# Cross attention with a sigmoid gate on one core: operands, memory blocks, stores and one gate reordered where the stages meet

**Trace summary.** One profiled execution on the slowest core, in us unless ns is written; L12 is line 12 of the kernel. 1 busy time (PEld: TensorE's weight loads), 2 busy tenths in 40 slices (PEclk: granted clock), 3 DMA queues, 4 the chain that ended last, 5 costly groups with the idle time before them and its releaser, 6 DMA issues.

```text
span 1676.2 us, 21469 instructions
## 1 busy us (share of the span) xinstructions
PE 1596.9 (95%) x6912; PEld 1312.4 (78%) x6912; DVE 1034.3 (62%) x1423; ACT 473.8 (28%) x777; POOL 18.0 (1%) x37
## 2 busy tenths in 40 slices
PE   6898898999999979999999999999999899999998
PEld 5687787888888758887788778887888788888886
DVE  5453658777777654465446664575445577676776
ACT  3222223222222242234222432243223321222221
POOL 0000000000000000000000000000000000000000
PEclk9899999999999989999999999999999999999999
DMA  9879744333333575757494748565555444445542
GB/s 174 189 184 230 167 115 138 101 100 113 118 114 108 130 176 160 176 146 195 136 203 136 180 115 196 148 177 146 165 172 153 142 167 162 175 163 175 175 165 104
DMA packets 188887, 259.32 MB, mean 155 GB/s; under 512 B 15040, under 2 KB 113344, under 8 KB 188608
## 3 DMA queue, kind: packets, MB, share of 16 engines
q1 hardware_dynamic: 188864, 259.06, 56.3%
HBM read 168.82 MB, written 88.08 MB: 153 GB/s over the span
## 4 chain that ended last, share of the span: by engine, by line
issue 99%; POOLq 0%; POOL 0%; DVE 0%; DVEq 0%
POOL rstd L538 0%; POOLq L536 0%; DVE region_f L1168 0%; POOLq L538 0%; DVEq L50 0%; POOL minus_half L534 0%; POOLq L1352 0%
## 5 line engine op out<-in xcount | busy, mean ns | idle before, releaser
L1185 PE MATMUL bank<-region_t,region_l 128*128 128x512 f32 x3072 | 712.7, 393 | 22.6 <-DVE region_l L246 15.6
L1185 PEld LDWEIGHTS bank<-region_t,region_l 128*128 128x128 f32 x3072 | 582.3, 190 | 149.2 <-issue 25.1
L1185 PE MATMUL bank<-region_n,region_l 128*128 128x512 f32 x1536 | 359.1, 393 | 10.0 <-DVE region_l L246 7.8
L1185 PEld LDWEIGHTS bank<-region_n,region_l 128*128 128x128 f32 x1536 | 291.0, 190 | 73.3 <-issue 7.6
L1185 PE MATMUL bank<-region_t,region_n 128*128 128x512 f32 x960 | 226.1, 399 | 33.6 <-DVE region_t L246 26.0
L1185 PEld LDWEIGHTS bank<-region_t,region_n 128*128 128x128 f32 x960 | 185.3, 194 | 74.1 <-DVE region_t L246 14.7
L675 ACT CAST region_l<-bank 128x512 fp32r<-128x512 f32 x128 | 75.2, 588 | 340.4 <-DVE bank L993 340.2
L211 DVE STREAM_TRANSPOSE region_f<-region_f 128x512 f32<-128x512 f32 (+3 forms) x85 | 121.0, 1426 | 70.2 <-DMA region_f<-in_x 42.6
L993 DVE STREAM_TRANSPOSE bank<-region_f 128x512 f32<-128x512 f32 x128 | 88.7, 716 | 120.2 <-DMA region_f<-prob_scratch 118.0
L1226 PE MATMUL bank<-region_t,region_l 128*128 128x512 f32 x576 | 135.9, 389 | 0.7 <-DVE region_l L246 0.7
L246 DVE TENSOR_TENSOR region_t<-region_f,region_t 128x1024 fp32r<-128x1024 f32 (+2 forms) x70 | 102.0, 1492 | 40.6 <-ACT region_t L550 39.1
(11 more groups left out here) (57 smaller groups left out, 848.6 us busy)
## 6 DMA issues: line engine op xcount, KB each, us to landing
region_f<-in_x SPq DMA_DIRECT2D x64, 512.0 KB, 4.6
region_f<-in_ctx SPq DMA_DIRECT2D x128, 256.0 KB, 6.2
prob_scratch<-prob SPq DMA_DIRECT2D x128, 256.0 KB, 2.7
region_f<-prob_scratch SPq DMA_DIRECT2D x128, 256.0 KB, 4.3
region_f<-in_x SPq DMA_DIRECT2D x128, 128.0 KB, 2.8
region_f<-zx_scratch SPq DMA_DIRECT2D x32, 512.0 KB, 3.6
out<-region_f SPq DMA_DIRECT2D x31, 512.0 KB, 2.8
q_scratch<-prob SPq DMA_DIRECT2D x8, 1024.0 KB, 9.9
```

Of the source, the lines that this page charges most:

```text
L1185: mm = nc.tensor.matmul(dst, lhs(a), rhs(b), start=first and n == 0, stop=last and n == len(PASSES) - 1)
```

**Timings so far.**

| what | value |
|---|---|
| median of 3 runs | 1678.97 us (1676.44 to 1681.39) |
| profiled execution, its own time | 1677.98 us |
| its span in the profile | 1676.2 us |
| TensorE busy (PE) | 1596.9 us, 95% of the span, 6912 matmuls |
| VectorE busy (DVE) | 1034.3 us, 62% |
| ScalarE busy (ACT) | 473.8 us, 28% |
| DMA packets' time, share of 16 engines | 56.3% |
| mean granted TensorE clock | 0.979 |

**Computes.**

```python
x = hidden_states      # (4, 1024, 1024);  memory = ctx_1024 (4, 2048, 512)
memory_proj = jnp.einsum('bme,de->bmd', memory, W_mem)
scores = jnp.einsum('bnd,bmd->bnm', hidden_states, memory_proj) / jnp.sqrt(jnp.float32(D))
attn = jax.nn.softmax(scores, axis=-1)
memory_context = jnp.einsum('bnm,bmd->bnd', attn, memory_proj)
gate_input = jnp.concatenate([hidden_states, memory_context], axis=-1)
gate = jax.nn.sigmoid(jnp.einsum('bnf,df->bnd', gate_input, W_gate) + b_gate)
fused = hidden_states + gate * memory_context
return fused * jax.lax.rsqrt(mean(square(fused), -1) + 1e-6) * norm_w
```

**Change tried.** At the seam of stage 1 and stage 2 pair 0's transposes, sums and splits run during the last block, its splits are signalled in the order FIRST, the last combined weight (A22) goes to a tile of its own, and the store of the last but one Q block goes behind the loads for pair 1. At the seam to stage 3 the first memory blocks go to other tiles (block 3 shares the tile of block 0), their transposes begin in the last but one pair, and the loads of the mn blocks go between the last stores, three ahead of the first exchange instead of two. At a change of batch the store of the unit's result and the load of the next Q go behind one memory block instead of three, and blocks 2 and 3 go behind the exchange. At the end of stage 3 the first gate product of stage 4 goes ahead of the last product with mn. The diff is cut: moved definitions and the tile parameters of the helpers are left out.

```diff
+        FIRST = (A11, A12, S3, S2, S1, A22, S4)
+        MT0_SLOT = (0, 1, 2, 0)
+        MT0_TF = [f_tile[k] for k in (8, 9, 8, 9, 2, 3, 4, 5)]
...
             load_zraw(0, 1)
-            store_q(6)
-            sp.wait_ge(w7_sum, 4)
-            load_bias(1)
             sp.wait_ge(zt_t, 1)
...
             load_zraw(1, 1)
+            store_q(6)
+            sp.wait_ge(w7_sum, 4)
+            sp.wait_ge(w7_ready, W7[S2])
+            load_bias(1)
             store_q(7)
...
             load_mt(0, 0)
-            pair_sp(NPAIR - 2, loads=False)
+            p = NPAIR - 2
+            store_zx(p, 0, slice(0, BANK), EV_C11, zx_stored[0])
+            sp.wait_ge(mt_t, HPJ)
+            load_mt(0, 3, MT0_SLOT[3])
+            store_zx(p, 1, slice(0, D), EV_C21, zx_stored[2])
+            sp.wait_ge(z_ready, NPROD * NPAIR - 1)
+            load_mt(0, 1)
+            store_zx(p, 0, slice(BANK, D), EV_C12, zx_stored[1])
             sp.wait_ge(z_ready, NPROD * NPAIR)
-            load_mt(0, 1)
             load_mt(0, 2)
-            pair_sp(NPAIR - 1, loads=False)
-            for i in range(3):
-                sp.wait_ge(zx_stored[i], 16 * NPAIR)
-            load_mt(0, 3)
+            store_zx(p + 1, 0, slice(0, BANK), EV_C11, zx_stored[0])
+            store_zx(p + 1, 1, slice(0, D), EV_C21, zx_stored[2])
...
-            for j in range(MN_FIRST):
-                mn_slot_free(0, j)
-                load_mn(0, j)
+            sp.wait_ge(mt_t, MTS)
+            load_mn(0, 1)
+            store_zx(p + 1, 0, slice(BANK, D), EV_C12, zx_stored[1])
+            sp.wait_ge(mt_ready, HPJ * 3)
+            load_mn(0, 2)
+            for i in range(3):
+                sp.wait_ge(zx_stored[i], 16 * NPAIR)
+            load_mn(0, 0)
             exchange(0, first=True)
-            for j in range(MN_FIRST, MB):
-                mn_slot_free(0, j)
-                load_mn(0, j)
+            sp.wait_ge(mt_ready, MTS)
+            load_mn(0, 3)
...
                 exchange(b * UPB + 7)
-                for j in range(1, MB):
+                store_am(b * UPB + 6)
+                load_next_mn(b, 1)
+                load_q_after_next(b * UPB + 7)
+                exchange(b * UPB + 8)
+                for j in range(2, MB):
                     load_next_mn(b, j)
-                store_am(b * UPB + 6)
-                step_sp(b * UPB + 7)
+                store_am(b * UPB + 7)
                 step_sp(b * UPB + 8)
...
+            act.wait_ge(w7_sum, 3)
+            for i in FIRST[0:3]:
+                z_split(0, i, free=False)
+            act.wait_ge(w7_sum, 4)
+            for i in FIRST[3:5]:
+                z_split(0, i, free=False)
             act.wait_ge(q_half, NBLOCKS)
-            act.wait_ge(w7_sum, 3)
             w7_split(S2, ef_y)
             w7_split(S1, ef_x)
-            evacuate(LAST, 0)
-            evacuate(LAST, 1)
-            act.wait_ge(w7_sum, 4)
-            for i in range(2):
-                z_split(0, i, free=False)
-            evacuate(LAST, 2)
-            for i in range(2, 5):
-                z_split(0, i, free=False)
-            evacuate(LAST, 3)
-            w7_split(A22, ef_x)
-            for i in range(5, 7):
+            for c in range(CT - 1):
+                evacuate(LAST, c)
+            act.wait_ge(q_done, NBLOCKS * CT)
+            w7_split(A22, w_t4f)
+            evacuate(LAST, CT - 1)
+            for i in FIRST[5:]:
                 z_split(0, i, free=False)
...
                     nc.vector.tensor_tensor(ef_y, ef_y, raw(0), ALU.add).then_inc(w7_sum, 1)
+                if k == LAST - 1:
+                    for u in range(2):
+                        z_transpose(0, u)
+                    dve.wait_ge(xt_ready, 2 * NBLOCKS - 1)
+                    z_sums(0)
+                    z_last_sum(0)
                 split_half(2 * k + 4, 1)
...
+            def z_split_first(*ids):
+                for i in ids:
+                    z_split(0, i, FIRST.index(i))
+            z_split_first(*FIRST[0:3])
             dve.wait_ge(xt_ready, 2 * NBLOCKS)
-            z_transpose(0, 0)
-            z_transpose(0, 1)
-            z_sums(0)
-            z_last_sum(0)
+            dve.wait_ge(w7_sum, 3)
+            nc.vector.tensor_tensor(w_t4f, raw(1), ef_y, ALU.subtract).then_inc(w7_sum, 1)
+            z_split_first(*FIRST[3:5])
             w7_split(S2, ef_y)
             w7_split(S1, ef_x)
-            dve.wait_ge(w7_ready, W7[S1])
-            nc.vector.tensor_tensor(ef_x, raw(1), ef_y, ALU.subtract).then_inc(w7_sum, 1)
+            dve.wait_ge(z_ready, 2)
+            dve.wait_ge(z_sum, len(SUM))
+            z_transpose(1, 0)
+            w7_split(A22, w_t4f)
             lower, upper = z_bias
...
-            for i in range(3):
-                z_split(0, i)
             dve.wait_ge(bias_loaded[0], 16)
+            dve.wait_ge(w7_ready, W7[S1])
             ev(0, 0, z_s1, z_a, lower)
-            z_split(0, 3)
-            z_split(0, 4)
+            z_split_first(A22)
+            dve.wait_ge(w7_ready, W7[A22])
             ev(0, 1, z_out_tile(0, 0), z_b, z_s1, EV_S1)
+            z_split_first(S4)
+            dve.wait_ge(z_ready, 6)
+            z_transpose(1, 1)
             dve.wait_ge(bias_loaded[1], 16)
             ev(0, 2, z_s2, z_a, upper)
-            w7_split(A22, ef_x)
-            for i in range(5, NPROD):
-                z_split(0, i)
+            dve.wait_ge(z_ready, NPROD)
+            z_sums(1)
             dve.wait_ge(block_stored, 16 * NBLOCKS)
             ev(0, 3, z_s4, z_d, upper)
-            dve.wait_ge(z_ready, 2)
-            z_transpose(1, 0)
-            ev(0, 4, z_out_tile(1, 1), z_a, z_s4, EV_S4)
-            ev(0, 4, z_s3, z_a, lower)
-            dve.wait_ge(z_ready, NPROD)
-            z_transpose(1, 1)
-            z_sums(1)
             z_last_sum(1)
...
                 z_split(1, i)
-            ev(0, 5, z_out_tile(1, 0), z_c, z_s3, EV_S3)
+            ev(0, 4, z_out_tile(1, 1), z_a, z_s4, EV_S4)
+            ev(0, 4, z_s3, z_a, lower)
             for i in range(2, 4):
                 z_split(1, i)
+            ev(0, 5, z_out_tile(1, 0), z_c, z_s3, EV_S3)
             dve.wait_ge(z_ready, NPROD + 2)
...
             z_transpose(2, 1)
-            z_sums(2)
             z_split(1, 6)
-            dve.wait_ge(z_ready, 2 * NPROD)
-            z_last_sum(2)
-            with dve.Fori(1, NPAIR - 2) as p:
+            def second_sums(i):
+                if i == 1:
+                    dve.wait_ge(z_ready, 2 * NPROD)
+                    z_sums(2)
+                    z_last_sum(2)
+                if i == 2:
+                    dve.wait_ge(z_sum, 3 * len(SUM))
+            pair_dve(1, between=second_sums)
+            with dve.Fori(2, NPAIR - 2) as p:
                 pair_dve(p)
-            pair_dve(NPAIR - 2, after=False)
-
-            def mt_transpose(b, h):
-                dve.wait_ge(mt_loaded[h // HPJ], (b + 1) * (16 * NQ))
-                if h >= 2:
-                    dve.wait_ge(mt_t, b * MTS + h // HPJ * HPJ)
...
+                rows = b_in[MT0_SLOT[j] if first else j].rearrange("p (b t j) -> p t b j", t=CT, j=SQ)
...
                         mn_split(mn_next, g)
+                last()
                 normalise_am(i, softmax and unit_after_next)
...
-            def first_memory(i):
-                if i < 2:
-                    mt_transpose(0, i)
-                elif i < 4:
-                    mt_split(0, i - 2)
-                    mt_transpose(0, i)
-                elif i == 4:
-                    mt_split(0, 2)
-                    mt_split(0, 3)
-                    mt_transpose(0, 4)
-                elif i == 5:
-                    mt_transpose(0, 5)
+            def block_first(i):
+                if i == 3:
+                    mt_transpose(0, 0, first=True)
+                if i == 4:
+                    mt_transpose(0, 1, first=True)
+            def memory_first(i):
+                if i == 0:
+                    mt_split(0, 0, first=True)
+                if i == 1:
+                    mt_split(0, 1, first=True)
+                    mt_transpose(0, 2, first=True)
+                if i == 2:
+                    mt_transpose(0, 3, first=True)
+                    mt_split(0, 2, first=True)
+                if i == 3:
+                    mt_split(0, 3, first=True)
+                    mt_transpose(0, 4, first=True)
+                if i == 4:
+                    mt_transpose(0, 5, first=True)
                     q_split_first(0, b_q)
...
-
-            pair_dve(NPAIR - 1, following=False, after=False, between=first_memory)
-            mt_split(0, 4)
-            mt_split(0, 5)
-            mt_transpose(0, 6)
-            mt_transpose(0, 7)
-            mt_split(0, 6)
-            mt_split(0, 7)
+                    mt_transpose(0, 6, first=True)
+                if i == 5:
+                    mt_split(0, 4, first=True)
+                    mt_transpose(0, 7, first=True)
```

(155 more changed lines are left out.)

**Predicted.** TensorE, busy for 95% of the span, was taken to bound the kernel. Terms of 7 (pairs), 11 (batch 0), 13 (changes of batch) and 7 us (last product) summed to 38 us, so 1641 us, between 1631 and 1654.

**After the run.** Change in run time: -2.2%.

The changed kernel takes 1641.42 us (median of 4, 1638.24 to 1642.25) against 1679.41 us of the kernel before on the same chip. The ratio is 0.9778, 95% interval 0.9765 to 0.9792: 38 us less. Its profiled execution, the fastest of the four, has a span of 1636.5 us against 1676.2, 39.7 us less. VectorE's busy time stays (1034.8 us against 1034.3). TensorE's falls by 15.3 us, from 1596.9 to 1581.6, and its idle time by the other 24.4. Most of the 15.3 us is time at the lower clock: seven lines of the timeline in stages 2 and 3 before took some 16 us more than as many matmuls take at full clock, two such lines after some 3 us.

The account below looks back on a forecast made before the run.

Parts of the forecast that it names:

- Changes of batch: Three changes of batch: Q's load stood behind three memory loads, costing 14.8 us; with Q behind one, 13 us gained.
- The feared end of 1685 us: Changes of batch: memory blocks 2 and 3 behind the exchange come some 12 us late each time, 44 us back; slower 0.02.
- Last product with mn: End of stage 3: unit 0's gate fills the 4.53 us wait and 2.7 us of slow clock go, 7 us.
- Pairs 0 and 1 of stage 2: Pair 0's transposes and sums, moved into 9.02 us of VectorE idling, let pair 1 be served earlier, 7 us.
- Seam to batch 0: First scores' and block 3's waits and slow clock go, block 3 loaded ahead into a free slot, 11 us.

**Why the time came out as forecast though two of its steps did not.**

The forecast was 1641 us, the measured time 1641.42. The main cause of the gain is the order of SyncE's transfers at a change of batch: with that order alone put back the kernel took 1653.90 us, 0.9870 of the kernel before beside it, and lost 15.5 of its 38 us. The agreement of the total is in part luck, as terms that were too small and one that was too large cancel. For the first pairs of stage 2, the seam to batch 0, the changes of batch and the last product 7, 11, 13 and 7 us were counted, and the traces show 8.4, 6.7, 16.9 and 7.3.

Changes of batch, counted 13 us, measured 16.9. The step was that the load of the next Q waits behind three memory loads. The mechanism is right and a little more than that: the result's store and Q's load share one tile, so before, the store's landing (12.0 us from its issue at 767.84 us to the issue of Q's load) and then Q's own 2.8 us came one after the other. With the store alone moved ahead of the three loads, Q's load still took 10.7 us to land and the kernel took 1649.12 us, between the whole change and none of it. The term was too small because 2 us were held back for a wait that might come up a unit later: only 0.23 and 0.57 us came, at the second and third change, and waits of 0.36 and 1.37 us behind the first change went too. The feared end of 1685 us, with the two memory blocks behind the exchange 12 us late at each change, did not come: the products with these blocks ran without a wait, 48 matmuls in 11.04 us each.

The Trainium skill, DMA: Bandwidth & Descriptors, section Queues, rings and completion order, says that each DMA engine takes the descriptors of one ring in the order of the ring. The traces agree: Q's load took 2.8 us where the transfers ahead of it had landed and 10.7 us behind twelve that had not.

Last product with mn, counted 7 us, measured 7.3, and right in its mechanism. The gate of unit 0 takes the place of a wait of 4.53 us, and the 48 matmuls behind it take 11.04 us instead of 13.93. With the gate alone put back, a wait of 4.60 us was there again, the last product with mn took 12.74 us instead of 11.04, and the stretch to the end grew by 6.5 us.

Pairs 0 and 1 of stage 2, counted 7 us, measured 8.4, but for the wrong reason. The step that failed was that pair 0's transposes and sums, moved into 9 us in which VectorE idles, let it serve pair 1 sooner. With those put back the kernel took 1638.96 us, and pairs 0 and 1 the same 38.08 us: in the changed kernel VectorE idles 5.23 us a little later, waiting for ScalarE's cast of the weight A22, and with the work put back 1.30 us of that are left. What counts is what VectorE has in its program ahead of the evacuation that product S2 of pair 1 waits for. With pair 2's sums put back ahead of it S2 waited 1.88 us; with pair 1's transposes and sums put back into the same stretch 2.12 us, and product A11 0.35; with both 4.93 and 0.35, against 4.77 and 0.71 before the change. These two orders make 7.35 of the 8.43 us. The idle time that was filled was real, but not the path.

Seam to batch 0, counted 11 us, measured 6.7. The waits that were to go, 1.95 us ahead of the first scores and 4.89 ahead of memory block 3, and the lower clock behind them, did go. The step that failed is that the rest would stay as it was, the wait ahead of the first product with mn above all. The transfers were pulled together, and some now land later than what waits for them. Block 3 loads ahead of block 1, VectorE stands 4.24 us for block 1's landing, and S3 of the last pair waits 2.61 us behind it. Three memory loads instead of two stand ahead of the first exchange, and the first product with mn waits 5.95 us instead of 3.26, while the scores ahead of it took 12.75 us instead of 11.12, at the lower clock. On the other side that product's own waits for its third and fourth block, 0.32 and 1.57 us, went. Each of the new waits moved when its load was moved, and the time did not change: with block 1 loaded first the wait of 2.61 us went and one of 3.17 us came ahead of the scores of unit 0, behind block 2's landing (1639.67 us); with one load behind the exchange the wait fell to 4.28 us and two of 0.35 and 1.27 us came behind it (1640.00 us). That the bandwidth of the transfers bounds this seam is not shown. These two runs suggest it, as does a busy share of 0.93 of the DMA engines in 570 to 580 us; a kernel that loads less there was not run. Nor was this seam put back as a whole, so its 6.7 us are read from the traces before and after alone.

Clock: 12 matmuls of block 3's scores took 5.46 us before, in a stretch (590 to 595 us) with a granted clock of 0.50, and 2.88 us is what 12 take at 1.00; these are the levels of 1.2 and 2.4 GHz. The Trainium skill, TensorE: Matmul & The Clock Gate, Part 1, says that the clock has just these two states, half and full; the rows at 0.50 and 1.00 agree with it. The change gives back some 13 us in this way, an estimate from the durations of such lines in the traces before and after, out of 39.7 us of the span. So the waits that went were worth clearly more together than their own length.

**What to carry to other kernels.**

Where one engine issues all transfers, read its own queue at a seam: a transfer that the next step needs goes ahead of larger ones that are needed later, and where a store and a load share a tile, the store first of all. Before counting on idle time that a change fills, see what stands in the engine's program ahead of the instruction that is waited for; moving work out of that stretch counts, and filling an earlier gap need not. When several transfers of a seam are pulled together, each wait that goes may come back at the next landing, so add up the seam and not its single waits.

**What the runs showed that was not expected.**

Waits of like length were followed by different clocks. In the kernel with the order at a change of batch put back a wait of 2.90 us was followed by 48 products in 12.79 us, and one of 3.00 us by 48 in 11.17. After waits of 2.06 and 2.07 us ahead of the scores of unit 1 they took 12.75 us in the kernel after and 11.16 in that kernel. So a wait of 2 to 3 us cost between nothing and some 1.7 us more than itself. Shorter ones could cost as much: in the kernel with pair 0's transposes and sums put back, 12 matmuls behind a wait of 1.82 us took 4.60 us instead of 2.88 (granted clock 0.72 in 557 to 563 us). In the kernel before, the six waits of 3.13 us and more in stages 2 and 3 were all followed by slow products.
